# Half-contraction pieces in six buffers, a head loaded over two queues and another order on VectorE, in an adapter product with a gated residual

## The chip, the core and the metric

The kernel runs on one core of one Trainium2 chip. The core has TensorE (matmuls), VectorE (DVE), ScalarE (ACT), GpSimd (POOL) and SyncE (SP, which here only issues DMAs), and 16 DMA engines that move data between HBM and SBUF. The metric is the device time of one execution in microseconds, median of the runs.

## What is computed

For each of 8 batches, a 512 x 2048 matrix `x` is multiplied by one of 16 weight matrices (2048 x 2048, picked by an id) and added to itself. Then each row is averaged over its first `length` columns, the 512 means are convolved with five taps, and the row is scaled by one plus the sigmoid of that.

```python
def _L0_cond_ref(x, adapter_ids, weight):
    w = weight[adapter_ids]
    return jnp.einsum('bsi,boi->bso', x, w)

def _L1_cond_ref(x, length, conv_w):
    mask = (jnp.arange(T)[None, :] < length[:, None]).astype(x.dtype)
    y = jnp.einsum('bet,bt->be', x, mask) / length.astype(x.dtype)[:, None]
    yc = lax.conv_general_dilated(y[:, None, :], conv_w, window_strides=(1,), padding=[(PAD, PAD)], ...)[:, 0, :]
    return x * jax.nn.sigmoid(yc)[:, :, None]

x = x + _L0_cond_ref(x, itok_B_0_15, L0_cond_weight)
x = x + _L1_cond_ref(x, itok_B_9_3973, L1_cond_conv_w)
```

## The kernel before

**Tiling.** The work is 16 *pairs* `n`: batch `b = n // 2`, half `p = n % 2` of the output columns. A pair is two *chunks* C0 and C1 (`c`) of 512 output columns. "Even pair" below is the first of a batch (p = 0), "odd pair" the second. The contraction of 2048 is cut into two halves `g`. The half g = 1, "plain", is multiplied as it is, in units `("C", c, w)`, w = 0 to 3, written C00 to C03 and C10 to C13. The half g = 0, "blocks", goes by seven products of 2 x 2 blocks (Strassen's scheme in Winograd's form), units `("P", r, v)`, written P20, P21, P10 and so on; "P1" means both units of product 1. The sums of x blocks are S1 to S4, those of weight blocks T1 to T4. `ORDER` (L33) is the order of the 22 units of a pair on TensorE: C00 to C03, P2, P1, P5, C10, P6, C11, P3, P7, C12, C13, P4.

**Precision.** Every fp32 operand is split in a rounded *high* part and a *low* part (the rest), and three matmuls are made: high by high, low by high, high by low. A plain unit is 24 matmuls, a unit of a product 12, a pair 360.

**Who does what.** SyncE loads `raw` pieces (L229): a piece is 512 columns of contraction of each of four quarters by 128 rows of x or of a weight chunk, z = 0 to 3 per chunk; four DMAs of 256 KB, each into 32 partitions, rows of 2 KB. Three `raw` buffers turn in a ring, so piece s waits until piece s-3 has been turned. VectorE turns pieces (32 x 32 block transposes, `turn`, L325): each piece takes two turns, one for the blocks (`wblk`, or the x areas) and one for the plain half (`wcl`, or x staged in areas 0 to 3). ScalarE rounds to the high parts (`round_w` L571, into a ring of three unit buffers; `round_plain_x`, `round_x`). GpSimd makes the low parts of most weight units and of x for P2, P1, P4; VectorE those of P1 and P5 (`lo_w`, L392), of plain x (`lo_plain_x`, L359) and of x for P5, P6, P3, P7 (`lo_x`, L366, here called x5, x6 and so on, after the product). VectorE also makes the S and T sums and adds finished PSUM sums to `x1`, which holds the residual (`add`, L421: cl21, g11, s1, e1, s2, s3, e12, cl22, b21), and the masked sums and row means. ScalarE makes the other row sums, opens the gate, scales and issues the stores.

**Order.** Each engine's order is written out by hand. VectorE's is L497 to L562: setup first (lengths L292, convolution band L314), then all turns of the first x and weight chunk, then per pair: the end of the last pair (b21, masked sums, means), S3 S2 S4, all eight turns of C1 (`turn_chunk`, which first waits for GpSimd's low part of C03, L340), x5, cl21, then low part and T1 for P1, g11, low part and T2 for P5, s1, x6, e1, T3, the next batch's x pieces (odd pairs only), s2, T4, s3, all eight turns of the next pair's C0 (waits for GpSimd's low part of C13, L344), e12, cl22. TensorE waits before C00 for cl22 of the pair before (L877), inside P1 for its low part (L803), before C10 for cl21 and inside it for e1 (L894, L896), and in C01 of an even pair for the means (`convolve`, L863). Additions are counted by one semaphore in the order of `READS` (L46).

**SyncE's order** (L254 to L278): x and weight pieces alternating for the first chunk, then per pair C1's pieces, the residual of the first 1024 columns (even pairs; waits for the last batch's store), the next x (odd pairs), the next C0's first three pieces, the residual of the other 1024 columns (even pairs), the fourth piece.

## Time and profile before

| | |
|---|---|
| median of 3 runs | 1523.31 us (1520.42 to 1524.78) |
| profiled execution | 1520.14 us, of it a span of 1518.3 us from first to last instruction |
| TensorE busy | 1356.5 us (89%), 5808 matmuls |
| VectorE / GpSimd / ScalarE busy | 1117.4 us (74%) / 833.0 us (55%) / 590.1 us (39%) |
| DMA | 201.33 MB read, 33.55 MB written, 155 GB/s over the span; SyncE's queue 58.4% of the 16 engines' time |
| mean granted clock of TensorE | 0.968 of full speed |

The busy share of TensorE counts time at either clock and overlaps of matmuls; what a change can win is read from its idle stretches and from the stretches at half clock, stage by stage. Idle time of the other engines costs nothing where TensorE does not wait for them.

### The profile page before, as it was taken

How to read it: one execution, taken by the hardware profiler on the slowest of the kernel's cores; microseconds unless marked ns; L12 is line 12 of the kernel's file. 1: busy time of each engine (PE TensorE's matmuls, PEld its weight loads, DVE VectorE, ACT ScalarE, POOL GpSimd, SP SyncE). 2: the span in 40 equal slices, each digit the busy share in tenths (PEclk: the TensorE clock that was granted, in tenths of full speed). 3: DMA queues.
4: the chain of work that ended last, by engine and by line, in shares of the span. 5: the costliest groups of instructions: out<-in, count | busy, mean ns of one | idle time of the engine just before them, and what ended most of it. 6: DMA issues, size and time to landing. Idle time of an engine off the chain costs nothing.

```text
span 1518.3 us, 16297 instructions
## 1 busy us (share of the span) xinstructions
PE 1356.5 (89%) x5808; PEld 1106.4 (73%) x5808; DVE 1117.4 (74%) x859; ACT 590.1 (39%) x714; POOL 833.0 (55%) x320
## 2 busy tenths in 40 slices
PE   0779998899989998899997999889988999989995
PEld 0658876788777887678876888668876788767884
DVE  5984877858887598866888578884877858887552
ACT  0433325433344343433344333443334533354333
POOL 0746456564647456563764647646456554647461
PEclk9989999899999999999999999999999999999998
DMA  9575576756855866848569566685586666865602
GB/s 203 118 205 111 111 168 179 208 126 131 176 178 166 181 131 133 238 126 189 112 139 249 138 140 138 169 240 119 122 176 179 189 138 131 175 183 151 139 1 111
DMA packets 109939, 235.97 MB, mean 155 GB/s; under 512 B 11554, under 2 KB 11554, under 8 KB 109858
## 3 DMA queue, kind: packets, MB, share of 16 engines
q1 hardware_dynamic: 100866, 201.37, 58.4%
q10 hardware_dynamic: 8992, 33.56, 5.9%
q8 instruction: 46, 0.75, 0.2%
q14 instruction: 35, 0.29, 0.1%
HBM read 201.33 MB, written 33.55 MB: 155 GB/s over the span
## 4 chain that ended last, share of the span: by engine, by line
PE 45%; DVE 23%; DMA 12%; issue 9%; POOL 6%; SPq 2%; ACT 1%; DVEq 1%; ACTq 0%
PE psum L814 8%; PE psum L823 8%; PE psum L816 8%; PE psum L858 7%; PE psum L852 7%; PE psum L850 7%; DMA raw<-weight 7%; POOL ring_lo L760 6%; DVE wblk L400 4%; DVE x L428 3%; DMA raw<-x 3%; DVE ring_lo L395 3%; DVE xs L374 2%; DVE wcl L328 2%; SPq L234 2%
## 5 line engine op out<-in xcount | busy, mean ns | idle before, releaser
L760 POOL TENSOR_TENSOR ring_lo<-wcl,ring_hi 128x1024 fp32r<-128x1024 f32 x128 | 334.0, 2622 | 493.8 <-ACT ring_hi L583 493.8
L760 POOL TENSOR_TENSOR ring_lo<-wblk,ring_hi 128x1024 fp32r<-128x1024 f32 x160 | 433.5, 2719 | 163.9 <-ACT ring_hi L583 163.9
L814 PE MATMUL psum<-ring_hi,xc_hi 128*128 128x512 f32 x1024 | 409.7, 400 | 81.8 <-DVE xc_lo L362 46.2
L583 ACT CAST ring_hi<-wblk 128x1024 fp32r<-128x1024 f32 x224 | 235.5, 1054 | 521.3 <-PE psum L823 239.4
L816 PE MATMUL psum<-ring_hi,xc_lo 128*128 128x512 f32 x1024 | 407.1, 398 | 0.0
L850 PE MATMUL psum<-ring_hi,xs 128*128 128x512 f32 x896 | 355.4, 397 | 0.0
L852 PE MATMUL psum<-ring_hi,xs 128*128 128x512 f32 x896 | 354.6, 396 | 0.0
L328 DVE STREAM_TRANSPOSE wblk<-raw 128x1024 f32<-128x1024 f32 x128 | 156.4, 1222 | 211.1 <-DMA raw<-weight 125.8
L858 PE MATMUL psum<-ring_lo,xs 128*128 128x512 f32 x896 | 248.3, 400 | 49.9 <-DVE ring_lo L395 47.2
L814 PEld LDWEIGHTS psum<-ring_hi,xc_hi 128*128 128x128 f32 x1024 | 197.2, 193 | 130.2 <-ACT ring_hi L583 46.9
L428 DVE TENSOR_TENSOR x<-psum,x 128x1024 f32<-128x1024 f32 x144 | 173.6, 1214 | 134.3 <-PE psum L858 117.6
L823 PE MATMUL psum<-ring_lo,xc_hi 128*128 128x512 f32 x1024 | 258.1, 391 | 0.0
L858 PEld LDWEIGHTS psum<-ring_lo,xs 128*128 128x128 f32 x896 | 170.3, 192 | 92.9 <-DVE ring_lo L395 51.9
L400 DVE TENSOR_TENSOR wblk<-wblk 128x1024 f32<-128x1024 f32 x128 | 224.6, 1773 | 10.4 <-POOL ring_lo L760 6.5
L816 PEld LDWEIGHTS psum<-ring_hi,xc_lo 128*128 128x128 f32 x1024 | 197.3, 193 | 41.2
L583 ACT CAST ring_hi<-wcl 128x1024 fp32r<-128x1024 f32 x128 | 133.1, 1051 | 238.1 <-DVE wcl L328 121.5
L823 PEld LDWEIGHTS psum<-ring_lo,xc_hi 128*128 128x128 f32 x1024 | 193.5, 189 | 40.5
L850 PEld LDWEIGHTS psum<-ring_hi,xs 128*128 128x128 f32 x896 | 172.6, 193 | 36.8
L852 PEld LDWEIGHTS psum<-ring_hi,xs 128*128 128x128 f32 x896 | 172.4, 192 | 36.7
L328 DVE STREAM_TRANSPOSE wcl<-raw 128x1024 f32<-128x1024 f32 x128 | 153.8, 1202 | 0.0
L374 DVE TENSOR_TENSOR xs<-xs 128x1024 f32<-128x1024 f32 x32 | 92.2, 2883 | 0.5
L639 ACT ACTIVATE junk<-x 128x512 bf16<-128x512 f32 x96 | 60.4, 629 | 66.2 <-DVE x L428 63.2
(44 smaller groups left out, 625.0 us busy)
## 6 DMA issues: line engine op xcount, KB each, us to landing
raw<-weight SPq DMA_DIRECT2D x512, 256.0 KB, 8.3
raw<-x SPq DMA_DIRECT2D x128, 256.0 KB, 8.3
x<-x SPq DMA_DIRECT2D x32, 1024.0 KB, 6.5
out<-x ACTq DMA_DIRECT2D x32, 1024.0 KB, 4.3
ids<-adapter_ids SPq DMA_DIRECT2D x1, 0.0 KB
len_i<-lengths ACTq DMA_DIRECT2D x1, 4.0 KB, 2.6
taps<-conv_w ACTq DMA_DIRECT2D x1, 2.5 KB, 4.4
```

The lines of the kernel that those rows point to most:

```text
L328: nc.vector.transpose(to.rearrange("p t (c b) -> p t c b", b=BLK), raw[s % RAWS][:, :, g * HALF:(g + 1) * HALF].rearrange("p c (t i) -> p ...
L374: nc.vector.tensor_tensor(area32(to), area32(a), area32(c), op).then_inc(s_made, 1)
L400: nc.vector.tensor_tensor(wblk_half(to, v), wblk_half(a, v), wblk_half(c, v), ALU.subtract).then_inc(t_made, 1)
L428: nc.vector.tensor_tensor(part_of, psum[:, acc], part_of, ALU.add).then_inc(acc_read, 1)
L583: nc.scalar.copy(ring_hi[:, g % RING, :], unit_source(u)).then_inc(hi_ready, 1)
L760: nc.gpsimd.tensor_tensor(ring_lo[:, g % RING, :], unit_source(u), ring_hi[:, g % RING, :].bitcast(F32), ALU.subtract).then_inc(lo_pool, 1)
L814: nc.tensor.matmul(acc, xc_hi[:, 2 * w + k, rows], hi, start=first(t) and k == 0, stop=False, skip_group_check=True)
L816: nc.tensor.matmul(acc, xc_lo[:, 2 * w + k, rows], hi, start=False, stop=False, skip_group_check=True)
L823: mm = nc.tensor.matmul(acc, xc_hi[:, 2 * w + k, rows], ring_lo[:, g % RING, k * ROWS:(k + 1) * ROWS], start=False, stop=last and k == 1, ...
L850: nc.tensor.matmul(psum[:, acc, h, :], xs[:, hi, 2 * v + j, rows], w_hi, start=first and v == 0 and j == 0, stop=False, skip_group_check=True)
L852: nc.tensor.matmul(psum[:, acc, h, :], xs[:, lo, 2 * v + j, rows], w_hi, start=False, stop=False, skip_group_check=True)
L858: mm = nc.tensor.matmul(psum[:, acc, h, :], xs[:, hi, 2 * v + j, rows], ring_lo[:, g % RING, j * ROWS:(j + 1) * ROWS], start=False, stop=v ...
```

## The change

A piece now holds one half of the contraction (g): four DMAs of 128 KB with rows of 1 KB, and one turn; there are six buffers of half the size, in the same memory. Loads of C0 and C1 come as four pieces of the blocks and four of the plain half. For the first chunk of all, plain pieces of x and weights come first, then x blocks, then weight blocks; of the first 14 pieces SyncE loads the quarters 0 and 1 (partitions 0 to 63) and ScalarE's queue quarters 2 and 3. VectorE's setup leaves the start: lengths go behind s2 of pair 0, the band behind its cl22, and SyncE holds the residual of columns 1024 to 2047 of batch 0 until the band is made, as its source is kept there. On VectorE the blocks of C1 are turned right after the end of the last pair and the plain half later (for pair 0 behind x5); cl21 goes behind the low parts of P5, e1 before x6, g11 behind T3; the next C0's blocks are turned before s3, its plain half after; in a batch's last pair x's plain half is turned first. On ScalarE C11 is rounded before the row sums, and on TensorE the convolution follows the whole of C01.

```diff
-READS = ["cl21", "g11", "s1", "e1", "s2", "s3", "e12", "cl22", "b21"]
+READS = ["cl21", "s1", "e1", "g11", "s2", "s3", "e12", "cl22", "b21"]
...
-    RAWS = 3
+    RAWS = 6
...
-    x_v = x.rearrange("n (z c b) (q i) -> n z q b c i", z=ZS, b=BLK, q=QUADS)
-    w_v = weight.rearrange("a (m z c b) (q i) -> a m z q b c i", m=CHUNKS, z=ZS, b=BLK, q=QUADS)
+    SETUP_STEPS = 12 + 2 * (CHUNKS - 1) + 1 + 2 * (TAPS - 1)
+
+    x_v = x.rearrange("n (z c b) (q g i) -> n z g q b c i", z=ZS, b=BLK, q=QUADS, g=2)
+    w_v = weight.rearrange("a (m z c b) (q g i) -> a m z g q b c i", m=CHUNKS, z=ZS, b=BLK, q=QUADS, g=2)
...
-        pieces += [("x", 0, z), ("w", 0, 0, z)]
+        pieces += [("x", 0, 1, z), ("w", 0, 0, 1, z)]
+    pieces += [("x", 0, 0, z) for z in range(ZS)] + [("w", 0, 0, 0, z) for z in range(ZS)]
     for n in range(N):
-        pieces += [("w", n, 1, z) for z in range(ZS)]
-        if n % PAIRS == PAIRS - 1 and n + 1 < N:
-            pieces += [("x", n // PAIRS + 1, z) for z in range(ZS)]
+        pieces += [("w", n, 1, 0, z) for z in range(ZS)]
+        pieces += [("w", n, 1, 1, z) for z in range(ZS)]
         if n + 1 < N:
-            pieces += [("w", n + 1, 0, z) for z in range(ZS)]
+            if n % PAIRS == PAIRS - 1:
+                pieces += [("x", n // PAIRS + 1, 1, z) for z in range(ZS)]
+                pieces += [("x", n // PAIRS + 1, 0, z) for z in range(ZS)]
+            pieces += [("w", n + 1, 0, 0, z) for z in range(ZS)]
+            pieces += [("w", n + 1, 0, 1, z) for z in range(ZS)]
+
+    HEAD = 14
     PIECE = {name: s for s, name in enumerate(pieces)}
+
+    def turns(*name):
+        return PIECE[name] + 1
...
-        raw = [sb(f"raw{i}", [P, ZS, ROWS]) for i in range(RAWS)]
+        raw = [sb(f"raw{i}", [P, ZS, HALF]) for i in range(RAWS)]
...
-                    sp.wait_ge(turned, 2 * (s - RAWS + 1))
-                for q in range(QUADS):
+                    sp.wait_ge(turned, s - RAWS + 1)
+                for q in range(QUADS // 2 if s < HEAD else QUADS):
...
+                if b == 0 and p == 1:
+
+                    sp.wait_ge(setup_steps, SETUP_STEPS)
...
-                for z in range(ZS):
-                    load_w(n, 1, z, adapter)
+                for g in range(2):
+                    for z in range(ZS):
+                        load_w(n, 1, g, z, adapter)
                 if p == 0:
                     load_residual(b, 0)
                 if p == PAIRS - 1 and n + 1 < N:
-                    for z in range(ZS):
-                        load_x(b + 1, z)
+                    for g in (1, 0):
+                        for z in range(ZS):
+                            load_x(b + 1, g, z)
                     adapter = adapter_of(b + 1)
                 if n + 1 < N:
-                    for z in range(RAWS):
-                        load_w(n + 1, 0, z, adapter)
-                if p == 0:
+                    for z in range(ZS):
+                        load_w(n + 1, 0, 0, z, adapter)
+                if p == 0 and b > 0:
                     load_residual(b, 1)
                 if n + 1 < N:
-                    for z in range(RAWS, ZS):
-                        load_w(n + 1, 0, z, adapter)
+                    for z in range(ZS):
+                        load_w(n + 1, 0, 1, z, adapter)
+                if n == 0:
+                    load_residual(b, 1)
...
+            def turn_blocks(n, c):
+
+                if n > 0 or c == 1:
+                    if c == 0:
+                        dve.wait_ge(lo_pool, pool_los(n - 1, ("P", 6, 1)))
+                    elif n > 0:
+                        dve.wait_ge(lo_pool, pool_los(n - 1, ("P", 4, 1)))
+                    if n > 0:
+                        dve.wait_ge(t_made, ts_made(n - 1, 4, 1))
+                for z in range(ZS):
+                    turn(("w", n, c, 0, z),
+                         wblk[:, 2 * c:2 * c + 2].rearrange("p s j o -> p (s j) o")[:, :, z * P:(z + 1) * P])
+
+            def turn_plain(n, c):
 
                 if c == 1:
                     dve.wait_ge(lo_pool, pool_los(n, ("C", 0, 3)))
                 elif n > 0:
                     dve.wait_ge(lo_pool, pool_los(n - 1, ("C", 1, 3)))
                 for z in range(ZS):
+                    turn(("w", n, c, 1, z), wcl[:, :, z * P:(z + 1) * P])
...
+            def turn_plain_x(b, z):
                 if b > 0:
+                    dve.wait_ge(unit_used, used(PAIRS * b - 1, ("P", 1, 1)))
+                turn(("x", b, 1, z), xs32[:, 0:4].rearrange("p a j r -> p (a j r)").rearrange(
+                    "p (k r) -> p k r", r=ROWS)[:, :, z * P:(z + 1) * P])
+
+            def turn_block_x(b, z):
+                if b > 0:
+                    dve.wait_ge(unit_used, used(PAIRS * b - 1, ("P", 6, 1) if z >= ZS // 2 else ("P", 5, 1)))
                 rows = slice(z % 2 * P, (z % 2 + 1) * P)
                 at = A21 if z >= ZS // 2 else A11
+                turn(("x", b, 0, z), xs32[:, at:at + 2].rearrange("p a j r -> p (a j) r")[:, :, rows])
...
-            prepare_lengths()
-            prepare_band()
             for z in range(ZS):
-                turn_x(0, z)
-                turn_w(0, 0, z)
-            for u in range(4):
-                lo_plain_x(0, u)
+                turn_plain_x(0, z)
+                turn(("w", 0, 0, 1, z), wcl[:, :, z * P:(z + 1) * P])
+            turn_block_x(0, 0)
+            turn_block_x(0, 1)
+            lo_plain_x(0, 0)
+            turn_block_x(0, 2)
+            turn_block_x(0, 3)
+            lo_plain_x(0, 1)
+            turn_blocks(0, 0)
+            lo_plain_x(0, 2)
+            lo_plain_x(0, 3)
             make_s1(0)
 
             for n in range(N):
@@ -508,76 +551,94 @@
                 ahead = p == PAIRS - 1 and n + 1 < N
                 if n > 0:
                     finish_pair(n - 1)
+                turn_blocks(n, 1)
                 if p == 0:
                     if b > 0:
                         lo_plain_x(b, 3)
-                    make_s234(b)
-                turn_chunk(n, 1)
-                if p == 0:
-
-                    dve.wait_ge(x_lo_pool, x_los_pool(b, ("P", 2)))
-                    dve.wait_ge(s_made, sums_made(b, "S4"))
-                    lo_x(b, 5, S1)
-                add_cl21(n)
+                    make_s32(b)
+                if n > 0:
+                    if p == 0:
+                        make_s4(b)
+                    turn_plain(n, 1)
+                    if p == 0:
+                        lo_x5(b)
                 lo_w(n, ("P", 1, 0))
                 make_t1(n, 0)
                 lo_w(n, ("P", 1, 1))
                 make_t1(n, 1)
-                add_g11(n)
+                if n == 0:
+                    make_s4(b)
                 lo_w(n, ("P", 5, 0))
                 make_t2(n, 0)
                 lo_w(n, ("P", 5, 1))
+                if n == 0:
+                    lo_x5(b)
+                    turn_plain(n, 1)
+                add_cl21(n)
                 add_s1(n)
                 make_t2(n, 1)
+                add_e1(n)
                 if p == 0:
                     lo_x(b, 6, S2)
-                add_e1(n)
                 make_t3(n, 0)
                 make_t3(n, 1)
+                add_g11(n)
                 if p == 0:
                     lo_x(b, 3, S4)
                     lo_x(b, 7, S3)
                 if ahead:
+                    for z in range(ZS):
+                        turn_plain_x(b + 1, z)
                     for z in range(ZS // 2):
-                        turn_x(b + 1, z)
+                        turn_block_x(b + 1, z)
                 add_s2(n)
+                if n == 0:
+                    prepare_lengths()
                 if ahead:
                     for z in range(ZS // 2, ZS):
-                        turn_x(b + 1, z)
+                        turn_block_x(b + 1, z)
                 make_t4(n, 0)
                 make_t4(n, 1)
                 if ahead:
                     lo_plain_x(b + 1, 0)
                     lo_plain_x(b + 1, 1)
                     make_s1(b + 1)
+                if n + 1 < N:
+                    turn_blocks(n + 1, 0)
                 add_s3(n)
                 if n + 1 < N:
-                    turn_chunk(n + 1, 0)
+                    turn_plain(n + 1, 0)
                 add_e12(n)
                 add_cl22(n)
+                if n == 0:
+                    prepare_band()
                 if p == PAIRS - 1:
                     masked_sums(b, range(2), "e12")
                 if ahead:
                     lo_plain_x(b + 1, 2)
             finish_pair(N - 1)
...
+            def load_head(name, source):
+                s = PIECE[name]
+                if s >= RAWS:
+                    act.wait_ge(turned, s - RAWS + 1)
+                for q in range(QUADS // 2, QUADS):
+                    act.dma_start(raw[s % RAWS][BLK * q:BLK * (q + 1)],
+                                  source[:, q].rearrange("n b c i -> (n b) c i")).then_inc(raw_loaded[s % RAWS], 16)
...
                 if u[0] == "C":
-                    act.wait_ge(turned, 2 * (PIECE[("w", n, u[1], ZS - 1)] + 1))
+                    act.wait_ge(turned, turns("w", n, u[1], 1, ZS - 1))
                 elif u[1] in (1, 2):
-                    act.wait_ge(turned, 2 * (PIECE[("w", n, 0, ZS - 1)] + 1))
+                    act.wait_ge(turned, turns("w", n, 0, 0, ZS - 1))
                 elif u[1] == 3:
-                    act.wait_ge(turned, 2 * (PIECE[("w", n, 1, ZS - 1)] + 1))
+                    act.wait_ge(turned, turns("w", n, 1, 0, ZS - 1))
...
-                act.wait_ge(turned, 2 * (PIECE[("x", b, ZS - 1)] + 1))
+                act.wait_ge(turned, turns("x", b, 1, ZS - 1))
...
+            load_head(("x", 0, 1, 0), x_v[bass.ds(0, 1), 0, 1])
+            act.wait_ge(ids_loaded, 16)
+            adapter = act.value_load(ids[0:1, 0:1], min_val=0, max_val=ADAPTERS - 1)
+            load_head(("w", 0, 0, 1, 0), w_v[bass.ds(adapter, 1), 0, 0, 1])
+            for z in range(1, ZS):
+                load_head(("x", 0, 1, z), x_v[bass.ds(0, 1), z, 1])
+                load_head(("w", 0, 0, 1, z), w_v[bass.ds(adapter, 1), 0, z, 1])
+            for z in range(ZS):
+                load_head(("x", 0, 0, z), x_v[bass.ds(0, 1), z, 0])
+            for z in range(HEAD - 3 * ZS):
+                load_head(("w", 0, 0, 0, z), w_v[bass.ds(adapter, 1), 0, z, 0])
+
+            act.dma_start(len_i[:, :], lengths.rearrange("(a n) -> a n", a=1).to_broadcast([P, B])
+                          ).then_inc(consts_loaded, 16)
...
-                if p == 0:
+                if closing:
                     round_x5(b)
                 round_w(n, ("P", 1, 0))
                 round_w(n, ("P", 1, 1))
+                if n == 0:
+                    round_x5(b)
...
+                round_w(n, ("C", 1, 1))
+                row_sum(n, 0, 0, "g11")
                 if p == 0:
                     round_x3(b)
                     round_x7(b)
-                round_w(n, ("C", 1, 1))
...
+                    plain(n, u, range(ST), lambda t: w == 0, w == 3).then_inc(unit_used, 1)
                     if w == 1 and p == 0 and b > 0:
-                        plain(n, u, (0, 1), lambda t: False, False)
                         convolve(b - 1)
-                        mm = plain(n, u, (2, 3), lambda t: False, False)
-                    else:
-                        mm = plain(n, u, range(ST), lambda t: w == 0, w == 3)
-                    mm.then_inc(unit_used, 1)
...
```

## Rows read from the trace of the kernel before

**Rows 1.** The page, part 1: TensorE's busy time, share, instructions.
```profile
PE 1356.5 (89%) x5808; PEld 1106.4 (73%) x5808; DVE 1117.4 (74%) x859; ACT 590.1 (39%) x714; POOL 833.0 (55%) x320
```

**Rows 2.** Busy time by stretch: stretch, length, engines' busy time, granted clock, DMA share, GB/s.
```profile
0.00:46.20 46.20, 0.00 (x0) 0.02 (x1) 27.17 (x44) 3.53 (x4) 1.41 (x9) 1.00 0.98 206
46.20:142.50 96.30, 86.27 (x360) 70.33 (x361) 77.32 (x47) 34.73 (x37) 61.41 (x22) 0.95 0.55 134
...
226.20:326.10 99.90, 87.66 (x366) 71.26 (x367) 77.24 (x59) 45.30 (x51) 57.44 (x22) 0.93 0.67 175
...
1416.90:1498.60 81.70, 81.70 (x361) 67.40 (x359) 39.92 (x33) 26.57 (x36) 44.26 (x18) 1.00 0.16 34
1498.60:1518.30 19.70, 0.90 (x7) 0.74 (x6) 3.09 (x7) 10.57 (x14) 0.00 (x0) 0.63 0.54 213
```

**Rows 3.** TensorE's waits, 226 to 1321 us: total us, times, longest.
```profile
PE psum L858 <- DVE ring_lo L395: 34.0, 8, 6.9
PE psum L814 <- DVE x L428: 32.1, 13, 4.1
PE psum L867 <- DVE mean L488: 8.3, 5, 2.9
PE psum L858 <- POOL ring_lo L760: 1.5, 6, 0.3
```

**Rows 4.** Busy time by stretch behind a hole; timeline of TensorE in P10.
```profile
230.60:234.00 3.40, 3.40 (x10) 2.67 (x9) 3.24 (x5) 0.09 (x1) 3.40 (x2) 0.51 1.08 225
...
268.87 0.79 PE L858 MATMUL psum<-ring_lo,xs 128*128 128x512 f32 x1 [6.64 <-DVE ring_lo L395]
```

**Rows 5.** Timeline of VectorE: start, us, line, operation, count, [idle before].
```profile
206.26 3.42 DVE L374 TENSOR_TENSOR xs<-xs 128x1024 f32<-128x1024 f32 x1
...
214.34 1.25 DVE L328 STREAM_TRANSPOSE wblk<-raw 128x1024 f32<-128x1024 f32 x1 [3.23 <-POOL ring_lo L760]
...
224.33 1.25 DVE L328 STREAM_TRANSPOSE wblk<-raw 128x1024 f32<-128x1024 f32 x1 [3.10 <-DMA raw<-weight]
...
226.62 2.31 DVE L428 TENSOR_TENSOR x<-psum,x 128x1024 f32<-128x1024 f32 x2
...
236.86 1.21 DVE L428 TENSOR_TENSOR x<-psum,x 128x1024 f32<-128x1024 f32 x1
...
263.07 1.25 DVE L328 STREAM_TRANSPOSE wblk<-raw 128x1024 f32<-128x1024 f32 x1 [6.97 <-DMA raw<-weight]
...
267.60 1.21 DVE L395 TENSOR_TENSOR ring_lo<-wblk,ring_hi 128x1024 fp32r<-128x1024 f32 x1
```

**Rows 6.** DMA packets, 26 to 42, 4.3 to 5 and 80 to 83 us.
```profile
DMA packets 1962, 3.57 MB, mean 223 GB/s; under 512 B 218, under 2 KB 218, under 8 KB 1962
...
DMA packets 171, 0.21 MB, mean 306 GB/s; under 512 B 67, under 2 KB 67, under 8 KB 171
...
DMA packets 319, 1.24 MB, mean 414 GB/s; under 512 B 16, under 2 KB 16, under 8 KB 319
```

**Rows 7.** Timeline of the head and of pair 0.
```profile
5.61 0.06 DVE L294 MEMSET mean<- 128x6 f32 x1 [5.61 <-DMA taps<-conv_w]
...
13.84 2.37 DVE L328 STREAM_TRANSPOSE xs<-raw 128x1024 f32<-128x1024 f32 x2
...
3.95 1.84 SPq L234 DMA_DIRECT2D raw<-weight  x4
...
1.65 1.28 ACT L589 ACT_TABLE_LOAD   x1 [1.65 <-PEq L925]
...
56.21 13.44 DVE L374 TENSOR_TENSOR xs<-xs 128x1024 f32<-128x1024 f32 x4
```

**Rows 8.** The page, part 6: DMA issues, count, KB each, us to landing.
```profile
raw<-weight SPq DMA_DIRECT2D x512, 256.0 KB, 8.3
raw<-x SPq DMA_DIRECT2D x128, 256.0 KB, 8.3
...
len_i<-lengths ACTq DMA_DIRECT2D x1, 4.0 KB, 2.6
```

78 lines of the change are left out of this document (35 added, 43 removed).

## The prediction

> **What bounds the kernel now.** I read the page first: TensorE is busy 89% of the span [rows 1], so what is left is its idle time and the time it runs at half clock. The busy times by stretch come next [rows 2]. The reader is to see three things there. Until 46.2 us TensorE does nothing. An odd pair can run without a hole: the last one takes 81.7 us for its 360 matmuls and is busy all through, 0.227 us each. An even pair (the first of a batch) takes 99.9 us with 12 us idle. From 226.2 us to 1498.6 us there are seven batches of two pairs, 1272.4 us or 181.8 us each. Two pairs at the odd pair's pace are 163.4 us, and the batch's convolution adds 0.8 us (six matmuls). So a batch loses 17.6 us.
>
> The waits of TensorE over six of these batches [rows 3] say where: 34.0 us for the low part of P1 or P5 made by VectorE, 32.1 us for VectorE's additions that free PSUM (before C00 and inside C10), 8.3 us for the row means, 1.5 us for GpSimd, together 12.7 us a batch. The rest, 4.9 us, is half clock: behind such a hole the granted clock is 0.51, the 1.2 GHz level, for 3.4 us or longer [rows 4].
>
> Why VectorE is late is read from its own order [rows 5]. The turning of C0's weights for pair 2 begins only when GpSimd releases the plain buffer (3.23 us idle), waits for the fourth piece (3.10 us), and only then come e12 and cl22, at 226.6 to 228.9 us, though their PSUM was complete 24 matmuls (P4's, 5.4 us) before 226.2 us. Behind that stand the sums, b21, S3, S2, S4 and the turning of C1's weights, which waits 6.97 us for its last piece; P1's low part is ready at 268.8 us, and TensorE has by then stood there for 6.64 us [rows 4].
>
> **The head.** Now 8 pieces of 1.05 MB must land before the first matmul, as rounding x waits for all of x. With 32-partition DMAs the rate is 223 GB/s [rows 6], 4.7 us a piece. Afterwards 8 half pieces (4.19 MB) suffice, and ScalarE issues the upper two quarters beside SyncE. The rate of that is not in the trace. Lower bound: 223 GB/s. Upper bound: 414 GB/s, the residual's 128-partition rows. I take 306 GB/s, measured when the last quarter of one piece and the first of the next were both in flight, the nearest thing to two quarters from two queues.
>
> The Trainium skill speaks against this step: "DMA: Bandwidth & Descriptors", section Rules for kernel authors, says that spreading DMAs over SP and ACT gives no bandwidth, as they share the same 16 engines. "SBUF — State Buffer", section Door 1, says that bandwidth depends on how many of 16 ports the partitions reach, and a 32-partition range reaches eight; the two queues' quarters lie on different halves. The 223 against 414 GB/s agree with the second. By the first page the head keeps 223 GB/s and the sum rises by 5 us.
>
> Step by step: SyncE issues a DMA in 0.46 us, the first weight piece at 3.95 us [rows 7]; I add 1.5 us for its way, between nothing and the 2.6 us that the 4 KB of lengths take from issue to landing [rows 8]. Then 7 half pieces, 3.67 MB at 306 GB/s, 12.0 us; one turn, 1.2 us: 18.7 us. VectorE's setup, from 5.61 us until the first turn at 13.84 us, leaves the head and goes behind s2 and cl22 of pair 0, where VectorE waits for TensorE; without that cover it would cost its 8.2 us. But ScalarE now rounds only after its last head DMA, which waits for the eighth turn: 0.9 us of issue, 0.9 us for lengths and taps, 1.28 us of table load, then two casts of 1.04 us. First matmul at 23.9 us: **-22.3 us**. Bounds: 21 (414 GB/s, table load hidden) to 29 us.
>
> **Pair 0** now takes 96.3 us [rows 2]. VectorE walks: low part u0, blocks of x, u1, the four blocks of C0, u2, u3, S1, the four blocks of C1, S3, S2. An operation with two SBUF inputs costs 1.2 us, but 3.36 us while GpSimd works [rows 7]. With 12 turns at 1.15 us and six contended operations, P1's low part comes some 32 us after the first matmul, where TensorE needs it after about 31 (27.2 to P1, 1.8 within it, 1.6 for the cold start). Then P5 waits until its x low part, put behind four low parts, three T and S4: about 10 us later, where TensorE has only 5 us of work. With half clock behind it some 11 us are lost instead of 14.6: pair 0 takes 93 us, **-3 us** (86 to 99).
>
> **Pair 1** now takes 83.7 us. SyncE stands at the residual of columns 1024 to 2047 until the band is made behind cl22 (part of the setup's 8.2 us; I take 5), and the eight pieces of C1 of pair 1 are queued behind it. Issue 1, 2 MB of residual at 414 GB/s 5, eight pieces of 2.35 us 19, latency 2: the last plain piece is turned some 35 us after C0's end, P1's low part 1.2 us later, and TensorE wants it at 34.5 (5.4 of P4, 27.2, 1.8). About 2 us lost: 83.7 us, **0 us** (-2 to +6).
>
> **The seven batches.** The number of turns, additions and low parts is the same. Moved: the blocks of the next C0 are turned before s3, in the time in which VectorE waited for GpSimd, so e12 and cl22 follow four turns instead of eight. From S1's end at 209.7 us: blocks 4.6, s3 1.2, plain 4.6 (GpSimd releases at 214.3 us) is 220.1 us, then e12 and cl22 when PSUM is complete, 223 us, 3 us ahead of C00 instead of 2.9 us late. Gone: the C00 hole, and the means' with it, which gain the same 5 us and a convolution one half unit later. For P1: from b21's start at 236.86 to its low part's end at 268.81 us is 32.0 us; less the 6.97 us for the piece (both halves of C1 now load in six buffers from 220 us on) and cl21's 1.13 us, which goes behind, 23.9 us of work remain. b21 can start when TensorE ends P4; P1 needs its low part 29.8 us after that. What is late next is GpSimd, whose C03, x2, P20 and x1 begin when C03 is rounded, some 9 to 11 us in (C00 used at 5.4, then sums and x2 on ScalarE), and take up to 3.4 us each: 25 us at the latest, then x5's rounding and two low parts, 28.5 us, still in time. e1 goes before x6's low part, so C10's hole of 1.4 to 2 us goes; x6 then ends where P6 begins, 0 to 0.5 us late. The waits added (blocks on P6's and P4's low parts, x's plain on P1) are over before VectorE reaches them. I leave 1.5 us a batch for margins this thin: 163.4 + 0.8 + 1.5 = 165.7, seven times 1159.9: **-112.5 us** (0 to 7 us a batch left: -123 to -74).
>
> **The end** after the last matmul, 19.7 us, is untouched. SyncE issues almost twice as many DMAs for the pieces, some 1250 by 0.46 us, 575 us; per piece 1.84 us under a transfer of 2.35 us.
>
> Sum: 23.9 + 93 + 83.7 + 1159.9 + 19.7 = 1380.2 us of span. The profiled execution took 1.84 us more than its span and lies 3.2 us under the median: **1385 us**.
>
> **The price of a 1 KB row.** The trace has none. 32-partition rows of 2 KB take 147 ns each on one of 16 engines (1744 in 16 us), 4 KB rows 158 ns (303 in 3 us) [rows 6]. By bytes at the first rate a 1 KB row takes 73 ns, by count 147 ns. But the same 2 KB rows ran at 306 GB/s, 107 ns, when two quarters were in flight, so 147 ns is no price of a row but of writing 32 partitions at a time. I take 73 to 84 ns (84: the line through 107 and 158 rounded). Then 163,840 rows [rows 8] and 16,384 of 4 KB make 910 to 1020 us of DMA time, under the cover of 1385.
>
> **Rivals.** (1) *DMA becomes the bound*: a 1 KB row costs as much as a 2 KB row. 163,840 by 147 ns over 16 engines, 1505 us, and 162 us of 4 KB rows, some 20 us uncovered at the ends: 1690 us. It decides from about 130 ns a row on, and eats into the gain from 115. For it: 2 KB and 4 KB rows differ little. Against it: the 107 ns. The Trainium skill's "DMA: Bandwidth & Descriptors", section Measured, asks for DMAs of 1 MB and shows small ones far below peak, which speaks for this rival, though by it the present 256 KB should already suffer and no run here shows smaller ones. (2) *VectorE is the bound in even pairs*: not the pieces but its contended operations set P1. In the worst order all of u2, u3, S3, S2, S4, x5 take 3.4 us and P1's low part comes 34 us after P4's end, 4 us late, with 4 us of half clock: 7 batches by 8, less the 1.5 each already counted: 1430 us. (3) *The head's two queues add nothing*: 5 us more, 1390 us.
>
> **How the numbers follow.** Forecast 1385 us (1362 to 1412) 0.71, with rival 3 in it; rival 2 and other partial gains (1412 to 1470) 0.16; better than 1362 us 0.03; rival 1 0.08, of which all is slower; no change, two of these against each other, 0.02. The range from 1360 to 1440 us leaves out rival 1 and the upper end of 2. The measurement tells 0.3%. Faster 0.90, same 0.02, slower 0.08.
>
> **What would show it.** First matmul at 21 to 29 us and the head's rate over 223 GB/s; no wait of C00 for cl22; P1's hole under 2 us in even pairs; the half clock rare; P5 of pair 0 waiting for x5. A DMA share at 100% through the middle and TensorE waiting behind turns would show rival 1; P1 waiting 4 us with contended sums before it, rival 2.

## The result and the profile after

The changed kernel takes 1453.41 us, median of 4 runs (1450.80 to 1454.40), against 1524.05 us (1520.42 to 1525.37): a ratio of 0.9537 (0.9516 to 0.9559). The gain is 70.6 us where 138 were forecast (1523.31 to 1385), and the time lies 13 us above the upper end of the range (1440 us). Medians are taken over the executions that agree; one, of the kernel below with C1's blocks turned right behind cl22, took 2664.1 us and is left out. The profiled execution took 1450.80 us, with a span of 1449.0 us.

The page of after, parts 1 and 6: busy time, share and instructions of each engine; DMA issues with count, KB each and us to landing. It answers [rows 1] and [rows 8].

```profile
PE 1345.7 (93%) x5808; PEld 1096.0 (76%) x5808; DVE 1166.4 (80%) x859; ACT 588.4 (41%) x714; POOL 861.3 (59%) x320
...
raw<-weight SPq DMA_DIRECT2D x1012, 128.0 KB, 3.8
```

Busy time by stretch of after: stretch, length, the five engines' busy time (TensorE, its weight loads, VectorE, ScalarE, GpSimd), granted clock, DMA share, GB/s. It answers [rows 2].

```profile
0.00:24.90 24.90, 0.03 (x1) 0.06 (x1) 13.85 (x12) 3.76 (x4) 1.74 (x9) 1.00 0.98 287
24.90:118.20 93.30, 86.56 (x360) 68.83 (x360) 86.44 (x71) 33.17 (x37) 57.42 (x22) 1.00 0.54 127
118.20:213.80 95.60, 84.65 (x360) 69.21 (x360) 76.93 (x58) 31.24 (x42) 49.61 (x19) 0.95 0.70 165
...
1255.20:1347.50 92.30, 86.54 (x368) 69.92 (x368) 77.47 (x57) 42.35 (x49) 61.74 (x23) 0.96 0.74 202
1347.50:1429.20 81.70, 81.70 (x361) 67.36 (x359) 39.56 (x33) 26.57 (x36) 42.01 (x17) 1.00 0.07 17
1429.20:1449.00 19.80, 0.91 (x7) 0.79 (x6) 3.09 (x7) 10.57 (x14) 0.00 (x0) 0.61 0.54 212
213.80:1429.20 1215.40, 1173.54 (x5083) 957.12 (x5082) 986.09 (x714) 509.62 (x620) 752.51 (x273) 0.99 0.64 162
```

The stretches are those of the forecast's sum, so they can be set side by side:

| stage | forecast | measured | off by |
|---|---|---|---|
| head, to the first matmul | 23.9 | 24.9 | +1.0 |
| pair 0 | 93 | 93.3 | +0.3 |
| pair 1 | 83.7 | 95.6 | +11.9 |
| seven batches | 1159.9 | 1215.4 | +55.5 |
| end | 19.7 | 19.8 | +0.1 |
| span | 1380.2 | 1449.0 | +68.8 |

A *hole* is a stretch in which TensorE stands. An odd pair still runs without one (81.7 us). An even pair takes 92.3 us instead of 99.9. Transfers don't set the time: TensorE's waits below name no DMA, and VectorE waits for pieces 17.5 us in the whole span (7.6, 6.1 and 3.8 us for x, the plain and the block pieces).

TensorE's waits of after from 213.8 to 1255.2 us (six batches): total us, times, longest. It answers [rows 3].

```profile
PE psum L938 <- DVE ring_lo L433: 20.4, 6, 3.8
PE psum L894 <- DVE x L466: 4.7, 6, 1.0
PE psum L894 <- DVE xc_lo L392: 4.4, 6, 0.8
PE psum L930 <- ACT ring_hi L644: 3.2, 1, 3.2
PE psum L938 <- POOL ring_lo L840: 1.9, 6, 0.3
PE psum L947 <- DVE mean L526: 1.4, 6, 0.2
```

The holes at C00 and before the convolution are nearly gone, the one inside C10 wholly. P1's is left: 20.4 of 36.0 us, once in every batch (1.6 us in the first of the six, 3.8 in the others). Per batch 9.4 us are lost (1215.4 / 7 - 163.4 - 0.8): 6.0 us of holes, and 3.4 us that are mostly time at the half clock behind P1's hole.

Timeline of TensorE in P10 of after, pair 14: start, us, line, operation, count, [idle before]. It answers [rows 4].

```profile
1291.21 2.07 PE L938 MATMUL psum<-ring_lo,xs 128*128 128x512 f32 x4 [3.78 <-DVE ring_lo L433]
1293.08 0.63 PE L930 MATMUL psum<-ring_hi,xs 128*128 128x512 f32 x1
```

Behind the hole a matmul takes 0.63 us in the row, and the granted clock from 1291 to 1295 us is 0.50, the 1.2 GHz level. From 1291.21 to 1297.64 us, where the row is 0.39 us again, 16 matmuls start; at the odd pair's 0.227 us each they would take 3.6 us, so the half clock costs 2.8 us here.

Timeline of VectorE ahead of that hole, in the same columns; P4 of pair 13 ends at 1255.2 us. It answers [rows 5].

```profile
1211.75 1.22 DVE L466 TENSOR_TENSOR x<-psum,x 128x1024 f32<-128x1024 f32 x1 [0.83 <-PE psum L938]
...
1228.85 4.53 DVE L438 TENSOR_TENSOR wblk<-wblk 128x1024 f32<-128x1024 f32 x2
1233.31 6.75 DVE L392 TENSOR_TENSOR xc_lo<-xs,xc_hi 128x1024 fp32r<-128x1024 f32 x2
1239.99 3.42 DVE L410 TENSOR_TENSOR xs<-xs 128x1024 f32<-128x1024 f32 x1
...
1253.50 2.31 DVE L466 TENSOR_TENSOR x<-psum,x 128x1024 f32<-128x1024 f32 x2
1255.74 1.99 DVE L513 SCALAR_TENSOR_TENSOR junk<-column,len_rel,x 128x512 bf16<-128x512 f32 x1
...
1257.88 2.65 DVE L513 SCALAR_TENSOR_TENSOR junk<-column,len_rel,x 128x512 bf16<-128x512 f32 x1
...
1260.47 3.40 DVE L392 TENSOR_TENSOR xc_lo<-xs,xc_hi 128x1024 fp32r<-128x1024 f32 x1
1263.80 1.21 DVE L466 TENSOR_TENSOR x<-psum,x 128x1024 f32<-128x1024 f32 x1
...
1274.27 10.11 DVE L410 TENSOR_TENSOR xs<-xs 128x1024 f32<-128x1024 f32 x3
1284.30 4.61 DVE L350 STREAM_TRANSPOSE wcl<-raw 128x1024 f32<-128x1024 f32 x4
1288.84 1.18 DVE L399 TENSOR_TENSOR xs<-xs 128x1024 fp32r<-128x1024 f32 x1
1289.94 1.21 DVE L433 TENSOR_TENSOR ring_lo<-wblk,ring_hi 128x1024 fp32r<-128x1024 f32 x1
```

No row between the first and the last carries an idle time: from 1211.75 us to behind the hole VectorE never waits. "Contended" below is an operation that is longer because GpSimd works beside it. b21 (1263.80) starts 8.6 us after P4's end. cl22 ends at 1255.8 us, 0.6 us behind P4, as T4 (1228.85), the low parts u0 and u1 and S1 ahead of it are contended; the other 8.0 us are the two masked sums and u2 between cl22 and b21, also contended (1.99, 2.65 and 3.40 us; a masked sum further on takes 0.75 us and an undisturbed low part 1.2 us).

### The profile page after: what moved, and what is told of

It reads as the page before. It is cut to its first block, busy times and chain, and to the rows that moved or that the text cites. A ratio compares the mean times of both kernels' runs of the same rounds, so it can differ in the third digit from the quotient of the medians.

```text
span 1449.0 us, 18031 instructions
## 1 busy us (share of the span) xinstructions
PE 1345.7 (93%) x5808; PEld 1096.0 (76%) x5808; DVE 1166.4 (80%) x859; ACT 588.4 (41%) x714; POOL 861.3 (59%) x320
## 4 chain that ended last, share of the span: by engine, by line
PE 36%; DVE 34%; issue 8%; POOL 5%; ACT 4%; SPq 3%; DMA 1%; DVEq 1%; ACTq 0%
PE psum L938 7%; DVE xs L410 6%; PE psum L930 6%; PE psum L932 6%; DVE wblk L438 6%; PE psum L894 6%; PE psum L896 6%; PE psum L903 6%; POOL ring_lo L840 5%; DVE wblk L350 5%; DVE wcl L350 4%; DVE x L466 4%; SPq L245 3%; DVE xs L350 2%; DVE xc_lo L392 2%
## 5 line engine op out<-in xcount | busy, mean ns | idle before, releaser
L840 POOL TENSOR_TENSOR ring_lo<-wblk,ring_hi 128x1024 fp32r<-128x1024 f32 x160 | 456.0, 2865 | 143.0 <-ACT ring_hi L644 142.3
L894 PE MATMUL psum<-ring_hi,xc_hi 128*128 128x512 f32 x1024 | 402.6, 393 | 37.6 <-DVE xc_lo L392 30.0
L896 PE MATMUL psum<-ring_hi,xc_lo 128*128 128x512 f32 x1024 | 400.2, 391 | 0.0
L438 DVE TENSOR_TENSOR wblk<-wblk 128x1024 f32<-128x1024 f32 x128 | 255.0, 2011 | 31.3 <-POOL ring_lo L840 27.4
L894 PEld LDWEIGHTS psum<-ring_hi,xc_hi 128*128 128x128 f32 x1024 | 193.2, 189 | 84.1 <-ACT ring_hi L644 28.9
L938 PEld LDWEIGHTS psum<-ring_lo,xs 128*128 128x128 f32 x896 | 169.9, 192 | 81.7 <-DVE ring_lo L433 37.4
L896 PEld LDWEIGHTS psum<-ring_hi,xc_lo 128*128 128x128 f32 x1024 | 193.3, 189 | 39.7
L350 DVE STREAM_TRANSPOSE wcl<-raw 128x1024 f32<-128x1024 f32 x128 | 148.4, 1211 | 37.4 <-POOL ring_lo L840 31.3
L350 DVE STREAM_TRANSPOSE wblk<-raw 128x1024 f32<-128x1024 f32 x128 | 148.3, 1212 | 14.3 <-POOL ring_lo L840 9.7
L433 DVE TENSOR_TENSOR ring_lo<-wblk,ring_hi 128x1024 fp32r<-128x1024 f32 x64 | 79.5, 1242 | 71.5 <-ACT ring_hi L644 71.5
```

The costliest lines, as they stand in the source:

```text
L350: nc.vector.transpose(to.rearrange("p t (c b) -> p t c b", b=BLK), raw[s % RAWS][:, :, :].rearrange("p c (t i) -> p t c i", i=BLK)).then_i ...
L438: nc.vector.tensor_tensor(wblk_half(to, v), wblk_half(a, v), wblk_half(c, v), ALU.subtract).then_inc(t_made, 1)
L840: nc.gpsimd.tensor_tensor(ring_lo[:, g % RING, :], unit_source(u), ring_hi[:, g % RING, :].bitcast(F32), ALU.subtract).then_inc(lo_pool, 1)
L894: nc.tensor.matmul(acc, xc_hi[:, 2 * w + k, rows], hi, start=first(t) and k == 0, stop=False, skip_group_check=True)
L896: nc.tensor.matmul(acc, xc_lo[:, 2 * w + k, rows], hi, start=False, stop=False, skip_group_check=True)
L938: mm = nc.tensor.matmul(psum[:, acc, h, :], xs[:, hi, 2 * v + j, rows], ring_lo[:, g % RING, j * ROWS:(j + 1) * ROWS], start=False, stop=v ...
```

## The experiments

**The held residual in pair 1.** SyncE issues the second residual of batch 0 only behind C1's pieces of pair 1.

```diff
-                if n == 0:
-                    load_residual(b, 1)
...
+                if n == 1:
+                    load_residual(0, 1)
                 if p == 0:
                     load_residual(b, 0)
```

> The changed kernel, but SyncE issues the residual of columns 1024 to 2047 of batch 0 (which waits until the band is made) behind the eight pieces of C1 of pair 1 instead of ahead of them. Theory A (that wait holds back the pieces behind it): in the changed kernel the first of these pieces is turned at 140.0 us, 9.75 us after VectorE was free, and TensorE stands 9.88 us in P1 of pair 1 with some 2.6 us of half clock behind it; here the turns begin at 130 us, the hole in P1 of pair 1 is under 1 us, and the whole is 11 to 13 us shorter, about 1441 us; nothing changes in the later batches. Rival B (pair 1 is late because VectorE's setup, 8 us of lengths and 10 us of band, is late itself): the hole shrinks by 3 us at most, about 1449 us.

Measured: 1441.07 us (1438.61 to 1443.32), ratio 0.9474 (0.9449 to 0.9499), 12.3 us less than after, as theory A had it. Pair 1 falls from 95.6 to 85.3 us and its P1 hole is gone; the batches behind it keep theirs. Busy time of its pair 1, columns as above:

```profile
120.30:205.60 85.30, 82.17 (x361) 67.50 (x361) 79.95 (x58) 31.29 (x42) 48.81 (x19) 1.00 0.70 172
```

The residual held SyncE's queue, and 10.3 of the 11.9 us by which pair 1 missed its forecast were this.

**GpSimd's operations made short.** Its low parts of the weights (all but the first units') cover 128 of 1024 columns, so the rest of those low parts is left out.

```diff
-                nc.gpsimd.tensor_tensor(ring_lo[:, g % RING, :], unit_source(u),
+                k = 2 * ROWS if g < RING else P
+                nc.gpsimd.tensor_tensor(ring_lo[:, g % RING, 0:k], unit_source(u)[:, 0:k],
```

> The changed kernel, but GpSimd makes the low parts of weights for 128 of 1024 columns only (the rest stays from the first use of the ring), so that it occupies its SBUF access for a fraction of the time; TensorE, VectorE and ScalarE issue the same instructions. Theory A (VectorE is full from T3 of an odd pair to P5 of the next even pair because its operations with two SBUF inputs wait for GpSimd's): u0, u1, S1, u2, u3, T3, T4 and S2 to S4 take 1.2 us instead of 2.3 to 3.4, some 20 us of VectorE are free in each batch, the 3.8 us hole in P1 of the even pairs and those of 0.7 us before C00 and C03 go, and a batch takes 164 to 166 us instead of 173.6: about 1390 us. Rival B (the number of VectorE's operations or the loads are the bound, whatever GpSimd does): the hole in P1 stays at 2 us or more and the whole at 1430 us or more.

Measured: 1365.36 us (one run). An even pair takes 82.3 us, an odd one 81.6; no hole is left in the seven batches. Pairs 0 and 1 get shorter too, by 8 and 11 us, which theory A's 1390 us had left out. VectorE of this kernel, in the stretch that answers the one above:

```profile
1151.07 2.31 DVE L438 TENSOR_TENSOR wblk<-wblk 128x1024 f32<-128x1024 f32 x2
...
1174.17 2.36 DVE L466 TENSOR_TENSOR x<-psum,x 128x1024 f32<-128x1024 f32 x2 [3.68 <-PE psum L904]
1176.44 0.74 DVE L513 SCALAR_TENSOR_TENSOR junk<-column,len_rel,x 128x512 bf16<-128x512 f32 x1
...
1190.02 3.73 DVE L410 TENSOR_TENSOR xs<-xs 128x1024 f32<-128x1024 f32 x3
```

The three S take 3.73 us instead of 10.11, a masked sum 0.74 instead of 1.99 to 2.65; over T4, u0, u1, S1, two masked sums, u2, u3 and the three S VectorE saves 20.5 us, and it now waits 3.68 us for TensorE ahead of e12. That GpSimd's own products came earlier can't be the reason: in after TensorE waited for them 3.2 us and ScalarE 2.3 us in the whole span, and VectorE not at all from 1211.75 us to P1's hole. So what stretches VectorE's operations is GpSimd working beside them, and this is the loss in the batches.

The Trainium skill, "SBUF — State Buffer", section SBUF: two separate sides, says that a VectorE operation with two SBUF inputs and a GpSimd operation that reads SBUF want the same pair of ports, that the one which starts first holds it for its whole instruction, and that the other is blocked. The trace agrees: an S takes 3.4 us in after and 1.2 us with GpSimd's operations short. VectorE's additions with one input from PSUM take a mean of 1.21 and 1.22 us in the two kernels.

**Masked sums on 8 of 512 columns.** This leaves out most of the sum in the row's one partly masked chunk.

```diff
-                        out=junk[:, 0, :],
-                        in0=column[:, :], scalar=len_rel[:, b:b + 1],
+                        out=junk[:, 0, 0:8],
+                        in0=column[:, 0:8], scalar=len_rel[:, b:b + 1],
```

> The changed kernel, but the four masked sums of a batch run over 8 of 512 columns, so about 5 to 6 us of VectorE's work between cl22 and b21 of the even pairs' start is left out. Theory A (VectorE has no idle time between T3 of the odd pair and P1 of the even pair, so whatever it does there comes out at P1): b21 starts 4 us earlier, P1's low part 5 us earlier, the hole of 3.8 us in P1 goes and with it the half clock behind it: 6 to 7 us a batch, about 1410 us. Rival B (P1 waits through GpSimd's low parts of C03, x2, P20, x1 and ScalarE's rounding of x5): the hole shrinks by 1 us at most, about 1445 us.

Measured: 1446.05 us (one run), 7.4 us less than after, with P1's hole unchanged (3.75 to 3.79 us behind the first batch). VectorE of this kernel:

```profile
1252.67 1.47 DVE L513 SCALAR_TENSOR_TENSOR junk<-column,len_rel,x 128x8 bf16<-128x8 f32 x1
...
1254.29 2.21 DVE L513 SCALAR_TENSOR_TENSOR junk<-column,len_rel,x 128x8 bf16<-128x8 f32 x1
...
1261.18 0.23 DVE L513 SCALAR_TENSOR_TENSOR junk<-column,len_rel,x 128x8 bf16<-128x8 f32 x1
```

Time and hole are what rival B forecast, but not by its mechanism: x5's and P1's low parts still follow the turns without idle time on VectorE, and b21 still starts 7.7 us after P4's end. Theory A fell, as the sums did not get short. Eight columns cost 1.47 and 2.21 us beside GpSimd and 0.23 us without it. Against 1.99, 2.65 and 0.75 us for 512 columns, the wait stays (1.24 us for the first, 1.90 and 1.98 us for the second), and only the operation's own 0.5 us goes. So b21 gains 0.9 us a batch; TensorE, whose small holes ahead of P1 shrink, reaches P1 as much earlier.

**C1's blocks turned right behind cl22.** Turns don't wait for GpSimd, so they might stand where it works.

```diff
                 add_cl22(n)
+                if ahead:
+                    turn_blocks(n + 1, 1)
...
-                turn_blocks(n, 1)
+                if p > 0 or n == 0:
+                    turn_blocks(n, 1)
```

> The changed kernel, but in the last pair of a batch VectorE turns the blocks of the next C1 right behind cl22, ahead of the masked sums, u2, b21 and the means, instead of behind them. Same instructions. Theory A (VectorE is full there and its two-input operations cost up to three times as much while GpSimd works; turns do not): the four turns now lie beside GpSimd's low parts of C00 to C02, and the masked sums, u2 and u3 in its idle time of about 6 us, which saves 4 to 5 us: the hole in P1 of the even pairs falls from 3.8 to under 1 us, the half clock behind it goes, about 6 us a batch: 1410 us. Rival B (the order within a full stretch of VectorE doesn't matter, only its number of operations does): P1's hole stays within 1 us, 1448 to 1458 us; if the means come late it is the convolution that waits.

Measured: 1452.60 us (three runs, 1452.38 to 1456.26), ratio 0.9555 (0.9524 to 0.9585): no gain, as rival B had it. P1's hole shrinks to 1.3 us all the same, and others take its place:

```profile
1274.43 0.39 PE L950 MATMUL psum<-mean,band 128*128 128x4 f32 x2 [1.51 <-DVE mean L526]
1294.83 1.20 PE L941 MATMUL psum<-ring_lo,xs 128*128 128x512 f32 x4 [1.26 <-DVE ring_lo L433]
1323.77 0.50 PE L933 MATMUL psum<-ring_hi,xs 128*128 128x512 f32 x1 [3.16 <-ACT ring_hi L647]
```

The last stands in every batch here, in after only in the first: TensorE, now earlier, reaches P30 before ScalarE, whose row sums wait 5.88 us for g11 behind a contended T3, with the rounding of x3, x7 and P30 queued behind them.

**e1 behind x6's low part, as before.**

```diff
-                add_e1(n)
                 if p == 0:
                     lo_x(b, 6, S2)
+                add_e1(n)
```

> The changed kernel with one part of its order undone: VectorE's e1 stands behind x6's low part again, in even pairs. Theory A (C10's hole of 1.4 to 2.0 us in the kernel before came from that order): a hole of 0.5 to 1.9 us returns in C10 of the even pairs, 7 to 14 us in all: 1460 to 1467 us. Rival B (C10 is free because VectorE reaches e1 earlier anyway): no change beyond 3 us, 1450 to 1457 us.

Measured: 1452.68 us, ratio 0.9548 (0.9532 to 0.9564), the same as after, as rival B forecast. C10's hole is back in every even pair, though, as theory A had it (1.5 us in most); later small ones (0.3 us) vanish. By itself that part of the change is worth nothing that these runs can tell.

**The head by SyncE alone.**

```diff
-                for q in range(QUADS // 2 if s < HEAD else QUADS):
+                for q in range(QUADS):
...
-            load_head(("x", 0, 1, 0), x_v[bass.ds(0, 1), 0, 1])
...
+            act.wait_ge(turned, 8)
```

> The changed kernel, but SyncE alone issues all four quarters of the first 14 pieces; ScalarE only waits for the eighth turn, as before. Theory A (two queues write two halves of the partitions at once, 345 GB/s in the head of the changed kernel): the head loads at 225 to 235 GB/s, 4.2 MB take 5 to 6 us longer, the first matmul comes at 30 to 31 us instead of 24.9, and the whole is 4 to 7 us longer: 1457 to 1460 us. Rival B (the queue that issues makes no difference to the rate): head and whole within 1 us.

Measured: 1460.77 us (1459.08 to 1464.14), ratio 0.9604 (0.9582 to 0.9626): 7.4 us more than after, with the first matmul at 31.45 us: theory A, though 0.8 us beyond its range. DMA packets from 6 to 18 us, with one queue and then (after) with two:

```profile
DMA packets 3079, 2.81 MB, mean 234 GB/s; under 512 B 340, under 2 KB 3079, under 8 KB 3079
```

```profile
DMA packets 4127, 3.77 MB, mean 314 GB/s; under 512 B 449, under 2 KB 4127, under 8 KB 4127
```

The second queue adds a third of the rate; from 12 to 18 us it is 344 against 231 GB/s. The issuing is not what limits the one queue: 128 KB every 0.46 to 0.49 us would be 268 GB/s or more.

**Four buffers instead of six.**

```diff
-    RAWS = 6
+    RAWS = 4
```

> The changed kernel with four raw buffers instead of six. Theory A (VectorE is full at the turn of a batch, and the buffers keep it from waiting for pieces there): the last four of eight pieces of a chunk are then loaded only while the first four are turned, VectorE waits 3 to 5 us per chunk, in the full stretch that comes out at P1 or at C00: 1465 to 1490 us. Rival B (loads are early enough with four): within 4 us of 1453 us.

Measured: 1514.60 us (1513.87 to 1515.35), ratio 0.9952 (0.9936 to 0.9969), 61 us more than after and 25 us beyond theory A's range. VectorE's waits of this kernel:

```profile
DVE wcl L350 <- DMA raw<-weight: 69.9, 75, 2.0
...
DVE xs L350 <- DMA raw<-x: 35.9, 27, 4.8
```

In after these two are 6.1 and 7.6 us. Most of the gain needs the six buffers: with four, the rest of the change is worth 0.5%. Four buffers of half a piece are less memory than the three whole ones of before, though, and six buffers with the old order were not run, so the 61 us are the price of two buffers here and not their share of the gain. In the head, too, four buffers at two queues bring 259 GB/s (6 to 18 us) and a first matmul at 31.55 us: the second queue brings less (259 against 314 GB/s) when it lacks free buffers to load.

**The orders put together.** The held residual as above; lengths and band at VectorE's start of pair 1; behind cl22 of a batch two blocks of C1, b21, the other two, all masked sums, the means, u2; on ScalarE x3, x7 and P30 ahead of the row sums that wait for g11.

```diff
                 add_cl22(n)
+                if ahead:
+                    turn_blocks(n + 1, 1, range(2))
+                    add_b21(n)
+                    turn_blocks(n + 1, 1, range(2, ZS))
+                    masked_sums(b, range(ST), "b21")
+                    row_means(b)
                     lo_plain_x(b + 1, 2)
```

> The changed kernel with four moves, same work: the held residual behind C1's pieces of pair 1 (as in the run of that alone, 12 us); lengths and band to VectorE's idle time at the start of pair 1; at a batch's end VectorE turns two blocks of the next C1, adds b21, turns the other two, and does all masked sums, the means and u2 after that, so that turns lie beside GpSimd's work and two-input operations in its pauses; ScalarE rounds x3, x7 and P30 before the row sum that waits for g11, which stood 3.2 us before P30 when the blocks alone were moved. Theory A (the even pairs' loss is VectorE's two-input operations held by GpSimd's): the even pair falls from 92.3 us to 84 to 87 us, the hole in P1 to under 1.5 us, none at P30: 1385 to 1405 us. Rival B (a new wait takes each old one's place, whatever the order): even pairs stay at 90 us or more and only the held residual's 12 us are won: 1435 to 1445 us.

Measured: 1416.45 us (1414.31 to 1417.49), ratio 0.9304 (0.9287 to 0.9322), short of the 1385 to 1405 expected. The holes of P1 and P30 are gone; the convolution now waits for the means, 2.9 to 3.5 us a batch:

```profile
1239.21 0.59 PE L952 MATMUL psum<-mean,band 128*128 128x4 f32 x2 [3.03 <-DVE mean L526]
```

**The convolution one and two units later.** From that version: u2 ahead of the masked sums, P20 rounded ahead of the gate, the convolution behind C02 and, in a second kernel, behind C03.

```diff
-                    masked_sums(b, range(ST), "b21")
-                    row_means(b)
                     lo_plain_x(b + 1, 2)
+                    masked_sums(b, range(ST), "b21")
+                    row_means(b)
...
-                    if w == 1 and p == 0 and b > 0:
+                    if w == 2 and p == 0 and b > 0:
```

> Starts from the version that makes all of C1's first turns, b21, the masked sums and the means at the end of a batch (1416.45 us, even pairs 89.3 us). There one hole is left in an even pair: the convolution stands 3.0 us for the row means in C01's end, with half clock behind it. Here the convolution goes one unit later, behind C02, the low part u2 goes before the masked sums, and ScalarE rounds P20 before it opens the gate. Theory A (VectorE is full from T3 of the odd pair to P1 of the even one, and its contended operations set when TensorE must wait, so a hole goes when its work fits before the need): the means have 5.4 us more and the hole of 3.0 us and its half clock go: even pair 85 to 87 us, 1385 to 1402 us. Rival B (the hole only moves: whatever order VectorE has, the same lateness comes back at C02's x low part, at the convolution or at P1): within 5 us of 1416.

> The same with the convolution behind C03, yet 5.4 us later. Theory A: if the hole is gone already one unit earlier, nothing more is to be had: within 4 us of that version; P5, whose PSUM the gate frees, waits at most 1 us for it. Rival B: within 5 us of 1416.

Measured: behind C02 1402.25 us (1399.77 to 1409.76), ratio 0.9221 (0.9180 to 0.9261), the fastest here with all the work in it, at the upper edge of theory A's range. Even pairs take 84.1 to 88.1 us from first to first matmul (90.9 to 91.5 in after); what is left in them is 0.7 us before C00, 0.4 to 1.6 us before the convolution and, in some, 2.2 us inside C10. Behind C03 it is 1460.80 us (1459.99 to 1461.53), which neither theory had. TensorE and then ScalarE of that kernel:

```profile
765.84 0.79 PE L935 MATMUL psum<-ring_hi,xs 128*128 128x512 f32 x1 [3.36 <-ACT ring_hi L649]
```

```profile
759.67 0.17 ACT L712 ACTIVATE gate<-psum 128x4 f32<-128x4 f32 x1 [14.68 <-PE psum L954]
...
764.75 1.04 ACT L649 CAST ring_hi<-wblk 128x1024 fp32r<-128x1024 f32 x1
```

The gate waits 14.68 us for the convolution at the head of ScalarE's queue; two scalings, a store, a third scaling and x4 come next, and only then P21 is rounded, 3.36 us too late.

## Why the prediction was partly right

The time lies outside the range, by the seven batches above all; the stages follow in order.

**Head: right.** First matmul 24.87 us instead of 23.9. The rate was 314 GB/s (306 taken), the activation table was not hidden (1.28 us at 21.13 us), as reckoned. Rival 3 is refuted by the run with one queue. The rule of the Trainium skill that the forecast weighed against this step ("DMA: Bandwidth & Descriptors", section Rules for kernel authors) does not hold here: 234 GB/s with SP alone against 314 with SP and ACT, and the measurement decides. The ports of the Trainium skill's "SBUF — State Buffer", section Door 1, fit it, though no run separated ports from queues.

**Pair 0: the number right by luck.** It took 93.3 for 93 us. P5 waits for x5, as forecast:

```profile
63.13 0.47 PE L930 MATMUL psum<-ring_hi,xs 128*128 128x512 f32 x1 [2.64 <-DVE xs L399]
```

But that wait is 2.64 us and not 5, and no half clock follows it (granted clock 1.00). In their place stand five small holes that the forecast did not have, 4.1 us together, and a start that cost 2.7 us instead of 1.6 (the first 13 matmuls are 0.43 us apart).

**The end, the price of a row: right.** 19.8 for 19.7 us. With rows of 1 KB one queue brings 234 GB/s where rows of 2 KB brought 223 [rows 6], so by bytes, not by count; rival 1 is refuted. (The line through 107 and 158 ns gives 82 ns for 1 KB, not 84; nothing hangs on it.)

**Pair 1: the step "until the band is made ... I take 5" failed.** The band stood behind a late cl22 and took 9.95 us, so it was ready 12.1 us after C0's last turn. VectorE and SyncE of after:

```profile
119.05 1.66 DVE L340 TENSOR_SCALAR band<-x,taps 128x384 f32<-128x384 f32 x1
...
128.44 0.56 DVE L345 TENSOR_TENSOR band<-band,x 128x384 f32<-128x384 f32 x1
...
140.00 1.25 DVE L350 STREAM_TRANSPOSE wblk<-raw 128x1024 f32<-128x1024 f32 x1 [9.75 <-POOL ring_lo L840]
157.21 1.18 DVE L433 TENSOR_TENSOR ring_lo<-wblk,ring_hi 128x1024 fp32r<-128x1024 f32 x1
```

```profile
129.02 0.91 SPq L261 DMA_DIRECT2D x<-x  x2
130.12 17.85 SPq L245 DMA_DIRECT2D raw<-weight  x32
```

VectorE stood 9.75 us before the first piece. The profile names GpSimd as its end, but the piece was only issued at 130.12 us, behind the residual (129.02), and in the first experiment that wait is gone with the residual moved. C0 was turned at 116.9 us, and P1's low part ended 41.5 us after that instead of 36. TensorE wanted it after 31.7 us instead of 34.5, as it had only 1.3 us of P4 left by then and not 5.4. So it stood 9.88 us, with half clock behind it. The mechanism, a held queue, was in the forecast; its size was not, as the setup's operations (8.2 us alone) moved to where GpSimd works.

**The seven batches: the step "b21 can start when TensorE ends P4" failed**, and with it most of the 55.5 us: P1's hole and the half clock behind it are some 6 of the 9.4 us a batch. It took VectorE as free at that point because its wait for GpSimd had gone from [rows 5]. The sum put cl22 3 us ahead of C00 and left out the two masked sums and u2 that stand between cl22 and b21, though [rows 5] shows their time: 7.9 us from cl22's end at 228.9 us to b21 at 236.86 us. In after it is 8.0 us, and cl22 ends 0.6 us behind P4 instead of 3 us ahead, as VectorE is full from 1211.75 us and T4 to S1 are contended. So b21 comes 8.6 us late. (With GpSimd's operations short the two sums and u2 take 2.8 us, 1176.44 to 1179.23 us there, and would have fit.) The stretch behind was counted: 23.9 us of work from b21 to P1's low part; measured 27.4, as S3, S2, S4 grew from 7.9 to 10.1 and u3 from 1.2 to 2.6. Together P1's low part came 36.0 us after P4's end where 29.8 were allowed; TensorE, itself held up by small holes, wanted it after 32.2 us and stood the other 3.8. Rival 2 named this mechanism (P1 4 us late, 4 us of half clock) and gave 1430 us; it missed b21's late start, the rest of the even pair's small holes and pair 1. It belongs to the range 1412 to 1470 us, which got a chance of 0.16 and holds the result. It should have been the forecast: the sum of VectorE's undisturbed operations fits, that of its contended ones doesn't.

**GpSimd in time, e1's place: right but without worth.** GpSimd's x1 ended at 1279.9 us, ahead of P1. C10's hole went as forecast, but the run with e1 put back is no slower.

**Where the expected gain went.** Moving one load brought back 12.3 us, 10.3 of them in pair 1's own stretch. Of the 55.5 us in the batches, orders that put turns and PSUM additions where GpSimd works, and contended operations where TensorE has slack, recovered some 33 us more (1441.07 to 1402.25, less 5.7 us that lie ahead of the seven batches). With GpSimd's operations short the remainder is gone as well (1365.36). What stays open is whether an order exists with full GpSimd work that comes nearer to that.

## What to carry to other kernels

Before an engine is taken as free at some point, add up its whole queue up to that point with the durations that its operations have beside the other engines, not only the stretch behind it. When one wait is removed, ask for each engine's queue what stands at its head (a held load, a gate, a row sum) and who is queued behind; three of the experiments here turned on that. Count the buffers that let loads run ahead, too: four instead of six cost 61 us here, more than the residual's move and all reorderings together gave back (51 us, 1453.41 to 1402.25).

## What was not expected of the hardware

A VectorE operation with two SBUF inputs beside GpSimd's costs the wait, however small it is: 128 x 8 elements took 1.47 to 2.32 us against 0.17 to 0.23. That goes for TENSOR_SCALAR, with one tensor input, too. VectorE of after, behind s2 of pair 0, while GpSimd works, and the same line in the kernel with the convolution behind C02, while GpSimd stands:

```profile
92.89 2.33 DVE L325 TENSOR_SCALAR len_rel<-len_f 128x8 f32<-128x8 f32 x1
```

```profile
118.95 0.17 DVE L325 TENSOR_SCALAR len_rel<-len_f 128x8 f32<-128x8 f32 x1
```

Not every operation waits: a RECIPROCAL in the same contended stretch of after (90.53 us) took its 0.20 us.

Block transposes and additions from PSUM kept their time throughout (means of 1.20 to 1.23 us and of 1.21 to 1.22 us in every kernel). Two DMA queues on different halves of the partitions reached 344 GB/s where one reached 231 (12 to 18 us), provided that buffers were free: with four instead of six, two queues brought 259 GB/s (6 to 18 us).
